# Order of work in a four-layer kernel: key rows ahead of the queries' split, units ahead of the fills, no unit in the last scan step

### What is the reference?

```python
# x: (4, 256, 256); ctx: (4, 256, 256); four layers, one after another
# L0: cross-attention, 16 heads of 16; keys and values from layernorm(ctx)
x = x + tanh(gate) * (softmax(q @ k.T / 4 + mask) @ v) @ Wo.T
# L1: RWKV block, 32 heads of 8, a recurrence over the 256 tokens
xa = layernorm(x); sx = shift(xa) - xa
xw, xk, xv, xr, xg = (xa + sx * (maa_i + lora_i(xa + sx * maa_x)) for i in "wkvrg")
w = exp(-exp(time_decay + tanh(xw @ decay_w1) @ decay_w2))
def step(s, (k, v, w, r)):
    a = k[:, None] * v[None, :]
    return a + w[:, None] * s, r @ (faaaa * a + s)      # new state, y
x = x + (groupnorm(y) * silu(xg @ Wg.T)) @ Wo.T
xc = layernorm(x); x = x + sigmoid(xr2 @ fWr.T) * (relu(xk2 @ fWk.T) ** 2 @ fWv.T)
# L2: grouped-query attention, 32 heads of 8, 8 key heads, layernorm behind it
# L3: two cross-attentions on ctx, 16 heads of 128 (wide keys and values ctx @ wk, ctx @ wv), then an MLP
```

### Which lines change?

In the first layer `spread0` is cut in two. In the odd steps the key rows of batch b + 2 are issued at chunk 0, ahead of the storing of that batch's split queries; the query rows stay at chunk 2. Seven of the eight first units (5 before) are computed ahead of the fill loop, and one (3 before) in its last chunk before the transposed scores. In the recurrent batches the unit of the last scan step is dropped from the scan and one is added behind it, so a batch has 7 in the scan; the wait for `hT_ready` moves behind the turn of the second half of y.

```diff
--- before.py
+++ after.py
@@ -540,6 +540,11 @@
 
         def spread0(sp, m):
 
+            spread_keys0(sp, m)
+            spread_queries0(sp, m)
+
+        def spread_keys0(sp, m):
+
             b, first = m // 2, m % 2 * HEADS_AT
             if m >= 4:
                 sp.wait_ge(st0_done, CHUNKS0 * (m - 3))
@@ -551,6 +556,11 @@
                              key_parts0[b, s].rearrange("c (d h) n -> (c d) (h n)", d=HALF0)[:, here]
                              .unsqueeze(0).to_broadcast([PARTS, PARTS * HALF0, n_here]))\
                     .then_inc(rows0_landed[m % 4], 16)
+
+        def spread_queries0(sp, m):
+
+            b, first = m // 2, m % 2 * HEADS_AT
+            here = slice(first * S, (first + HEADS_AT) * S)
             sp.wait_ge(query0_kept, 16 * 2 * PARTS * (b + 1))
             for s in range(2):
                 sp.dma_start(q_rows0[m % 4][0:ROWS0, s, :, :],
@@ -593,10 +603,12 @@
                 if n >= 0 and n % 2 == 0 and b + 2 < B and i == 4:
                     keep_keys0(sp, b + 2)
                 if n >= 0 and n % 2 == 1 and b + 2 < B:
+                    if i == 0:
+                        spread_keys0(sp, 2 * b + 4)
                     if i == 1:
                         keep_queries0(sp, b + 2)
                     if i == 2:
-                        spread0(sp, 2 * b + 4)
+                        spread_queries0(sp, 2 * b + 4)
                 if n >= 2 and n % 2 == 0 and b + 1 < B and i == 1:
                     spread0(sp, 2 * b + 3)
                 if n == 4 and i == 2:
@@ -712,7 +724,7 @@
                 queries(1, T1)
                 pe.wait_ge(loaded["ctxT"], 16)
                 pe.wait_ge(loaded["quarter"], 16)
-                for u in range(FIRST - 3):
+                for u in range(FIRST - 1):
                     if u == 1:
                         pe.wait_ge(values0_ready, 1)
                     if u >= 2:
@@ -773,7 +785,7 @@
                     if n == STEPS0 - 1 and i == 6:
                         pe.wait_ge(max0_rows_ready, STEPS0)
                         front_pe(1, pe, O1, None)
-                    if -3 <= at < 0:
+                    if at == -1:
                         u = FIRST + at
                         pe.wait_ge(ahead_copied, u - 1)
                         project_ahead(pe, (J1, O0)[u % 2], u)
@@ -857,11 +869,11 @@
                 act.wait_ge(loaded["const"], 16 * 2)
                 act.activation(gate[:, 1:2], gate[:, 0:1], ACT.Tanh).then_inc(gate_ready, 1)
                 act.wait_ge(mask_ready, 4)
-                for u in range(FIRST - 3):
+                for u in range(FIRST - 1):
                     copy_first(act, (J1, O0)[u % 2], u)
                 for at in range(-LEAD0, LAST0):
                     n, i = at // CHUNKS0, at % CHUNKS0
-                    if -2 <= at < 1:
+                    if at == 0:
                         copy_first(act, (J1, O0)[(FIRST + at - 1) % 2], FIRST + at - 1)
                     if at >= 1:
                         exponents(at - 1)
@@ -1723,7 +1735,7 @@
 
         EACH = [12, 12, 12, 20]
         UNIT0 = [FIRST + sum(EACH[:b]) for b in range(B)]
-        IN_SCAN = 8
+        IN_SCAN = DIM1 - 1
 
         def rwkv_block():
             step = stage_names()
@@ -1973,13 +1985,14 @@
                             front_pe(following, pe, S1, None)
                         if j == 0:
                             pe.wait_ge(exp_ready, 1)
-                        else:
+                        elif j < IN_SCAN:
                             pe.wait_ge(ahead_copied, u0 + 1 + j)
-                        project_ahead(pe, J0, u0 + 1 + j)
+                        if j < IN_SCAN:
+                            project_ahead(pe, J0, u0 + 1 + j)
                     pe.wait_ge(bonus_ready, 1)
-                    pe.wait_ge(hT_ready, 1)
                     ahead_late(0)
                     turn_y(1, O1)
+                    pe.wait_ge(hT_ready, 1)
                     if following == 2:
                         pe.wait_ge(loaded["w2"], 16 * 5)
                         keys2_pe(pe, J1, 0)
@@ -2000,6 +2013,7 @@
                         ahead_late(9)
                         project_fv(2)
                         ahead_late(10)
+                        ahead_late(11)
                     else:
                         for n in range(1, EACH[b] - 1 - IN_SCAN):
                             ahead_late(n)
@@ -2116,7 +2130,6 @@
                     act.wait_ge(xf_ready, 3)
                     act.wait_ge(xg_ready, 1)
                     front_act(following, act, b_next, S1, None)
-                    copy_ahead(act, J0, u0 + 8)
                     if following == 2:
                         keys2_act(act, J1, 0, 1)
                         act.wait_ge(bq_ready, 1)
@@ -2138,6 +2151,7 @@
                         late(9)
                         fetch_fv(2)
                         late(10)
+                        late(11)
                     else:
                         for n in range(2, EACH[b] - 1 - IN_SCAN):
                             late(n)
```

### Where does the old version spend its time?

One profiled execution on the slowest core, in us unless ns is written; L12 is line 12 of the kernel. 1 busy time (PEld: TensorE's weight loads), 2 busy tenths in 40 slices (PEclk: granted clock), 3 DMA queues, 4 the chain that ended last, 5 costly groups with the idle time before them and its releaser, 6 DMA issues.

```text
span 1326.6 us, 17919 instructions
## 1 busy us (share of the span) xinstructions
PE 1231.8 (93%) x6064; PEld 863.9 (65%) x6064; DVE 794.0 (60%) x2354; ACT 537.3 (40%) x1233; POOL 216.7 (16%) x429
## 2 busy tenths in 40 slices
PE   7788889898989788999999799999999999999999
PEld 4366555464645343444443588888888888888877
DVE  4443327685858346787785566666666666666620
ACT  3143343343535333555455344334333344343332
POOL 3122005242424211102011100000000000000000
PEclk9798789898999879999999999999999999999999
DMA  7434623101011545533524823030303030500000
GB/s 230 140 111 126 198 90 127 72 32 64 34 63 42 152 146 150 181 126 119 171 75 142 303 86 127 1 127 1 128 1 128 1 128 0 191 1 0 1 8 24
DMA packets 100650, 127.58 MB, mean 96 GB/s; under 512 B 6736, under 2 KB 78576, under 8 KB 98320
## 3 DMA queue, kind: packets, MB, share of 16 engines
q1 hardware_dynamic: 99936, 126.14, 29.1%
q10 hardware_dynamic: 624, 0.30, 0.1%
HBM read 79.33 MB, written 46.79 MB: 95 GB/s over the span
## 4 chain that ended last, share of the span: by engine, by line
PE 78%; DMA 8%; DVE 5%; ACT 3%; POOL 2%; issue 2%; SPq 1%; ACTq 0%; POOLq 0%; DVEq 0%
PE J L2450 8%; PE TT L2458 8%; PE J L2470 8%; PE OO L1079 4%; PE TT L2434 4%; PE S L2424 4%; PE OO L2424 4%; PE OO L1076 3%; PE J L324 2%; PE J L1079 2%; PE S L636 2%; PE J L1345 2%; PE OO L2691 2%; DMA km<-query_parts 2%; PE S L324 1%
## 5 line engine op out<-in xcount | busy, mean ns | idle before, releaser
L2528 ACT ACTIVATE PT<-TT 128x512 f32<-128x512 f32 x128 | 76.4, 597 | 282.8 <-PE TT L2434 282.8
L2563 POOL COPY On<-probs 128x8 f32<-128x8 f32 x128 | 29.2, 228 | 471.3 <-DVE probs L2598 442.1
L2609 DVE TENSOR_SCALAR QK<-J,cols 128x256 f32<-128x256 f32 x126 | 61.0, 484 | 70.4 <-PE J L2450 70.4
L2598 DVE TENSOR_SCALAR probs<-probs,inv 128x257 f32<-128x257 f32 x256 | 79.1, 352 | 4.5
L1079 PE MATMUL OO<-ctxT,weights_a 128*128 128x512 f32 x136 | 69.9, 638 | 12.2 <-SPq L308 9.4
L2434 PE MATMUL TT<-ident,probs 128*128 128x128 f32 x512 | 76.9, 273 | 2.6 <-DVE probs L2598 2.6
L1076 PE MATMUL OO<-weights_a,ctxT 128*128 128x512 f32 x136 | 67.8, 622 | 10.3 <-SPq L308 6.1
L2434 PEld LDWEIGHTS TT<-ident,probs 128*128 128x128 f32 x512 | 63.9, 141 | 16.3 <-DVE probs L2598 3.4
L2604 DVE COPY km<-TT 128x256 f32<-128x256 f32 x128 | 54.2, 424 | 30.8 <-PE TT L2458 30.5
L2317 DVE TENSOR_TENSOR_SCAN early<-km,early 128x256 f32<-128x256 f32 x64 | 64.3, 1045 | 10.9 <-ACT early L2088 10.1
L2458 PE MATMUL TT<-PT,weights_a 128*128 128x256 f32 x256 | 66.6, 383 | 0.0
(11 more groups left out here) (414 smaller groups left out, 2721.5 us busy)
## 6 DMA issues: line engine op xcount, KB each, us to landing
wide_keys<-weights_a SPq DMA_DIRECT2D x64, 256.0 KB, 2.1
wide_values<-weights_a SPq DMA_DIRECT2D x56, 256.0 KB, 2.0
query_parts<-weights_a SPq DMA_DIRECT2D x48, 192.0 KB, 2.8
weights_a<-wide_keys SPq DMA_DIRECT2D x16, 512.0 KB, 7.2
weights_a<-wide_values SPq DMA_DIRECT2D x16, 512.0 KB, 8.3
early<-wide_keys SPq DMA_DIRECT2D x16, 512.0 KB, 8.0
early<-wide_values SPq DMA_DIRECT2D x16, 512.0 KB, 9.3
weights_a<-key_parts SPq DMA_DIRECT2D x16, 288.0 KB
```

Source lines behind the costliest of these rows:

```text
L2528: act.activation(PT[:, n % 2, :], T0[:, :], ACT.Copy).then_inc(pt3_ready, 1)
L2598: ins = dve.tensor_scalar(P_[n % 2][:, qt, :], P_[n % 2][:, qt, :], inv[:, qt, n % 32:n % 32 + 1], None, ALU.mult)
```

### What were the times without the change?

| | |
|---|---|
| median of 3 runs | 1323.19 us (1320.06 to 1329.7) |
| the profiled execution | 1328.43 us, its span 1326.6 us |
| TensorE busy, matmuls | 1231.8 us, 93% of the span |
| VectorE busy | 794.0 us, 60% |
| ScalarE busy | 537.3 us, 40% |
| GpSimd busy | 216.7 us, 16% |
| mean granted clock of TensorE | 0.961 |
| chain that ended last | PE 78%, DMA 8%, DVE 5%, ACT 3%, issue 2%, POOL 2% |

### What happened to the run time?

Run time went down by 1.6%.

| | before | after |
|---|---|---|
| median | 1326.45 us (1320.06 to 1330.3, 4 runs) | 1302.93 us (1301.74 to 1308.46, 4 runs) |
| ratio | | 0.9839, 95% interval 0.9807 to 0.9872 |
| span of the profiled execution | 1326.6 us | 1301.2 us |
| TensorE busy | 1231.8 us | 1222.6 us |
| mean granted clock | 0.961 | 0.970 |

The two medians lie 23.5 us apart; the ratio, to which the interval belongs, makes it 21.4 us faster (1326.45 x 0.0161), with an interval of 17.0 to 25.6 us. The forecast gave its largest chance (0.54) to a change within 1%; it came out 1.6% faster, for which it had 0.42.

What follows compares the result with a forecast made beforehand. TensorE, busy for 93% of the span, was taken to bound the kernel almost everywhere. Terms +1 - 7 - 5.1 - 1.2 - 2 = -14.3 gave 1308.9 us; with 1.6 us kept back, 1310.5 us, range 1303 to 1319.

Steps and rivals of the forecast that it cites:

- The opening: Before the first fill: two more units fit TensorE's 3.87 us idle, but the third rows land at 66.30 regardless; +1 us.
- The key rows: First layer, third batch: query rows alone on the queues land near 98, not 103.67; -5.5 us, and -1.5 us for slow matmuls.
- The turn of y: Recurrent batch ends: without the last scan step's unit the turn comes some 2 us earlier; 1.7 us gained at three borders each.
- The clock at the batch starts: Recurrent batch starts: the first unit of a batch (3.67 us) may run faster; -2 us.
- The fourth batch: Fourth recurrent batch: a gain of 1.2 us from the earlier turn, against 1.7 us at each of three borders.
- The 1.6 us kept back: Whole kernel: 1.6 us held back for waits that the gains uncover, moving the forecast from 1308.9 to 1310.5 us.

### Why was the prediction right in its direction and too small in its sum?

**The main cause.** The forecast was 12.7 us, measured are 21.4 us (17.0 to 25.6). The gain comes from two places of about equal weight. In the first layer the key rows of the third batch no longer stand behind the storing of its split queries: the stretch between the third and the fourth turn of the maxima, which held TensorE's wait of 6.93 us for these rows, went from 25.8 to 26.6 us in four traces without the new order to 16.6 to 16.7 us in three of four with it (17.65 us in the fourth). With that one batch's key rows moved and nothing else, the kernel took 1316.43 us beside 1322.0 us (ratio 0.9947, interval 0.9925 to 0.9968). In the recurrent block the turn of y (TensorE's transposing of the scan's last output, which VectorE's normalisation and so the end of a batch wait for) comes 2 us earlier, and the next batch starts at full clock: batches 1 to 3 became 1.8, 4.1 and 3.2 to 4.9 us shorter, 9.2 to 10.9 us in all. With that part alone the kernel took 1309.24 us beside 1320.52 us (ratio 0.9882, interval 0.9828 to 0.9935). 9.3 and 9.2 to 10.9 make 18.5 to 20.2 us, in the interval of the whole change.

**The opening: right that nothing is gained, wrong in where the time goes.** The forecast was that two units of matmuls moved into the wait ahead of the first fill (the scores that find the maxima) gain nothing, since the third set of rows lands at 66.30 us whatever TensorE does; the wait for them was to grow by the 3.4 us saved, at a cost of 1 us. With the units alone the kernel measured a ratio of 1.0008 (0.9972 to 1.0043), and the first matmuls on those rows began at 66.55 us. But the wait there did not grow: it was 1.90 us, and 1.70 us in the whole change, where the matmuls began at 68.92 us; the six traces with the units in their old place had 1.92 to 3.19 us. The time went into a new wait ahead of it, 2.03 us and 2.43 us for the maxima that the transposed scores need, where there had been 0.9 us. The half-clock matmuls behind the third rows (four in 1.03 to 1.04 us instead of 0.61) were there in both traces, but also in one of the six with the old units, so they are not shown to be the units' cost.

**The key rows: right in mechanism, too small.** The forecast halved the 17.5 us that the pair of transfers took and came to 5.5 us of wait and 1.5 us of clock. The term was mis-sized: with the key rows out of the way the query rows, issued at 94.59 us, held up no fill, which ran at 100.96 us. From issue to fill it had been 13.6 us before (90.08 to 103.67) and was at most 6.4 us after, so more than half of it went, and with it the whole wait of 6.93 us. The stretch became 9.3 us shorter instead of 7; the 2.4 us beyond the wait are what the slow matmuls behind it had cost. The row of before from which the 13.6 us are counted:

```profile
90.08 0.74 SPq L556 DMA_DIRECT2D km<-query_parts  x2
```

From 103 to 110 us the granted clock had been 0.54 before; after, from 96 to 104 us, it was 1.00:

```profile
103.00:110.00 7.00, 6.33 (x25) 4.80 (x26) 1.07 (x5) 1.67 (x3) 0.69 (x1) 0.54 0.23 81
```

```profile
96.00:104.00 8.00, 7.78 (x65) 5.88 (x64) 2.88 (x13) 4.13 (x8) 1.44 (x7) 1.00 0.73 183
```

(First the kernel before, then the one after; the third column from the end is the granted clock.) The Trainium skill, "TensorE: Matmul & The Clock Gate", section "HAM oscillation — how this bites in real kernels", says that a wait for a transfer can drop the clock, so that the next piece of work starts slow. The traces agree: the wait of 6.93 us was followed by matmuls at a granted clock of 0.54, so it was paid for twice.

**The turn of y: right.** The forecast was that dropping the last scan step's unit brings the turn of y, and so VectorE's normalisation and the end of the batch, some 2 us forward, 1.7 us of it kept at each of three borders. The turn came 1.99 us earlier after the last gather, and batch 1, which starts at full clock in any case, was 1.8 to 1.9 us shorter. Putting the turn ahead of one unit, with all units left in the scan, shortened batch 1 by the same 1.87 us and took the kernel to 1315.42 us beside 1320.52 us (ratio 0.9956, interval 0.9929 to 0.9982): for this term it is the turn's place that counts, not how many units the scan has.

**The clock at the batch starts: right in mechanism, too small.** 2 us were allowed for the first unit of a batch perhaps running faster. It did at all three starts, 1.98 us instead of 3.7 to 3.8, and with the transposes and matmuls behind it batches 2 and 3 each gained 1.4 to 3.1 us beyond the turn. The waits there sum to much the same in the kernel with only the turn moved (3.0 to 3.1 us) as in the changed one (1.13 and 1.78 us), but in one piece they were followed by the low clock at two of three starts, and with a unit between them at none of nine (three starts in each of three traces). That the unit between the waits keeps the clock is the reading that fits; with three starts on one side and sums that differ by 0.2 to 0.3 us it is not proved. The Trainium skill, "Perfetto Trace Analysis", section "Matmul Optimizations", says that the engine scales its power with its use and asks for matmuls "back-to-back in batches". These starts bear out the first half and not the advice: twelve matmuls back to back and then one wait of 3.0 us (the turn alone moved) kept the clock at one start of three, eight and four with a wait between and behind them (the change) at nine of nine.

**The fourth batch: wrong.** 1.2 us were counted for it, and it took 97.61 us after 97.02 us (96.75 and 97.57 us in the two other traces with the changed batches, 97.0 to 99.5 us in the five without). Its waits, in the trace after and then in the one before:

```profile
420.40 1.11 PE L316 MATMUL TT<-ident,probs 128*128 128x128 f32 x4 [6.15 <-DVE probs L2367]
...
435.57 0.69 ACT L1104 ACTIVATE weights_a<-S,cols 128x512 f32<-128x512 f32 x1 [6.76 <-DMA wide_keys<-weights_a]
436.31 7.88 PE L1091 MATMUL S<-ctxT,weights_a 128*128 128x512 f32 x12 [3.88 <-ACT weights_a L1104]
...
450.92 3.60 PE L1091 MATMUL S<-ctxT,weights_a 128*128 128x512 f32 x8
456.24 0.60 PE L1327 MATMUL S<-early,weights_a 72*128 72x256 bf16 x4 [1.73 <-SPq L308]
```

```profile
447.84 1.12 PE L316 MATMUL TT<-ident,probs 128*128 128x128 f32 x4 [6.15 <-DVE probs L2353]
...
462.67 1.98 PE L1079 MATMUL S<-ctxT,weights_a 128*128 128x512 f32 x4 [3.27 <-ACT weights_a L1092]
```

The turned block of line 316 began 61.77 us into the batch, 3.7 us earlier than before (447.84 - 382.39 = 65.45). But ScalarE's next copy then waits 6.76 us for a store, which the queue issues behind the next layer's rows, and TensorE waits 3.88 us for that copy (before 3.27); the three units behind it took 7.88 us, where three units at full clock took 5.32; and the unit from the scan now lies at the end, where little was idle. Nothing is left of the 3.7 us. How it divides among these three was not tested.

**The 1.6 us kept back** for newly uncovered waits were not worked out from a row. Such waits did appear, the 2.43 us for the maxima in the opening and what undid the fourth batch, but beside the two terms that were too small they did not weigh.

**What stays open.** In the late first layer the stretch from the sixth to the eighth turn of the maxima took 26.0 to 28.4 us in five traces and 33.0 to 34.5 us in three, among the latter the profiled run before, and 26.04 us in one whose first layer was untouched. So the two profiled spans (25.4 us apart) show more than the change: the profiled execution before, 1328.43 us, is the second longest of 21 of that kernel, and the part behind the recurrent block, which the change leaves alone, took 847.2 us in it against 845.0 us after. What tips the late stretch into the slow form was not settled. All four traces with the third batch's key rows moved have the short form (26.3 to 28.4 us) and one of the four without, so the new order may also make it more frequent; that is not shown. Whether the units cost 1 us or nothing is also below what these runs can tell.

### What carries over to other kernels?

The transfers of one engine's program were issued in its order: key rows stored from 72.95 us went out at 86.13 us, behind queries that were split only at 82.86 us. So a load whose data have long been ready should stand ahead of the first one that waits for something, and its worth is the wait plus the slow matmuls behind the wait (here 6.93 and 2.4 us). At a meeting of engines look for the instruction that starts the longest tail on another engine (here the turn that VectorE's normalisation needs), put it ahead of work that only fills, and try laying the filling work so that it cuts the remaining gap in two. Work moved into a wait ahead of a transfer that something else releases gained nothing here (ratio 1.0008).

### What did the runs show of the hardware?

TensorE's granted clock went with the idle time ahead of a batch, and with how it was cut. A gap of 4.7 us was followed by a slow unit at all twelve batch starts that had one (3.37 to 3.78 us against 1.98), a gap of 3.0 to 3.1 us at two of three, two gaps of 1.0 to 1.1 and 1.7 to 1.8 us with one unit between them at none of nine. The size of the gap alone does not decide it: in the first layer four matmuls behind a gap of 2.26 us took 1.04 us, and the same four behind one of 3.19 us took 0.61 us. And the same stretch of the same first-layer code ran at a granted clock of 0.75 in one kernel's trace and 0.88 in another's, 8.5 us apart: a single pair of traces can overstate or hide a change of 0.6%.
